# Attended rows turned by transposing DMAs, and a new order of the groups in an attention slot

### Which function is being tuned?

```python
phi_q, phi_k = relu(q @ RF), relu(k @ RF)                # per block and head (16 heads of 64)
kv = einsum('bhnr,bhnd->bhrd', phi_k, v)
out = einsum('bhnr,bhrd->bhnd', phi_q, kv)
out = out / (einsum('bhnr,bhr->bhn', phi_q, phi_k.sum(2))[..., None] + 1e-6)
x = x + out.reshape(b, n, 1024) @ W_out + b_out           # the "projection"
h = relu(x @ W1[lang] + b1[lang])                         # the adapter of the block's language
s = x + h @ W2[lang] + b2[lang]                           # the "sums"
y = (s - mean(s)) * rsqrt(var(s) + 1e-5) * gamma[lang] + beta[lang]
scores = softmax(y @ router_w)                            # the "routing": the two best of 8 experts
x = x + moe(y, scores)
```

### What does the change do?

The attended rows are split into halves as they lie (`o_rows`), and one transposing DMA for each batch, issued on SyncE's queue, writes them turned into `ot`; the eight transposes on TensorE and `o_tr` go. The projection moves into the next slot and into PSUM bank 6, which it shares with the turned outputs `y` and the routing. The adapter's sums and the normalization of a batch move from the end of one slot to the start of the next on VectorE. Within a slot the groups stand in another order on TensorE, ScalarE and VectorE; the arithmetic of the products stays. In the diff, `earlier(g, b, k)` is the batch k slots back, and `link` a wait of VectorE.

```diff
@@ buffers @@
-        ot = sb("ot", [P, 2, HP, 2, P], F16)
+        o_rows = sb("o_rows", [P, 2, 2, HD], F16)
+        ot = sb("ot", [P, 2, 2, HP, P], F16)
...
+        def turn_rows(sp, g, b):
+            A = earlier(g, b, 1)
+            if not alive(A):
+                return
+            ab = A[1] % 2
+            before_a = earlier(*A, 2)
+            if before_a:
+                wait(sp, att_mm, before_a[0], before_a[1] + 1)
+            else:
+                sp.wait_ge(fold_lo.sem, 32)
+            wait(sp, o_lo, A[0], A[1] + 1)
+            sp.dma_start(ot[:, ab].rearrange("p h k t -> p (h k) t"), o_rows[:, ab].rearrange("p h n -> p (h n)"),
+                         transpose=True).then_inc(ot_in[ab].sem, 16)
...
@@ kv_products @@
-                wait(pe, x1_done, before_b[0], before_b[1] + 1)
+                wait(pe, o_done, before_b[0], before_b[1] + 1)
                 before_c = earlier(g, b, 2)
                 if before_c:
                     wait(pe, s_done, before_c[0], before_c[1] + 1)
...
@@ att_out @@
-            wait(pe, o_lo, g, 2 * b + 2)
-            three_passes(pe, bank[3][:], [(lambda h, k=k: ot[:, b % 2, k, h, :], lambda h, k=k: wo[:, k, h, :])
+            wait(pe, ot_in[b % 2], g, b // 2 + 1)
+            before_b = earlier(g, b, 2)
+            if before_b:
+                wait(pe, exp_done, before_b[0], before_b[1] + 1)
+            three_passes(pe, bank[6][:], [(lambda h, k=k: ot[:, b % 2, h, k, :], lambda h, k=k: wo[:, k, h, :])
                                           for k in range(HP)]).then_inc(att_mm.sem, 1)
...
@@ y_transposes @@
-                wait(pe, o_lo, n1[0], 2 * n1[1] + 2)
+                wait(pe, x1_done, n1[0], n1[1] + 1)
...
@@ tensor_slot @@
             if A:
                 kv_products(pe, A)
             if Bb:
-                x1_transposes(pe, Bb)
+                att_out(pe, Bb)
+            if A:
+                attend(pe, A)
+            if heavy:
+                k_or_v(pe, g, b, 1)
             if C:
                 y_transposes(pe, C)
-            if heavy:
-                k_or_v(pe, g, b, 1)
-            if A:
-                attend(pe, A)
             if Bb:
-                adapter_h(pe, Bb)
-            if C:
-                route(pe, C)
+                x1_transposes(pe, Bb)
             if heavy and b == 0:
                 for i in range(HP):
                     q_block(pe, g, i)
+            if C:
+                route(pe, C)
             if heavy:
                 k_or_v(pe, g, b, 2)
-            if A:
-                o_transposes(pe, A, Bb)
+            if Bb:
+                adapter_h(pe, Bb)
+            if heavy:
+                k_or_v(pe, g, b, 3)
             if Bb:
                 adapter_out(pe, Bb)
             if C:
                 count(pe, C)
-            if heavy:
-                k_or_v(pe, g, b, 3)
-            if A:
-                att_out(pe, A)
...
@@ scalar_slot: the order is now first keys' high half, kv, o_rows, second keys, yt, x1t, queries, exp, first values, hf, second values, adapter's weights, stores @@
+            if A:
+                ab = A[1] % 2
+                wait(act, o_done, A[0], A[1] + 1)
+                before_a = earlier(*A, 2)
+                if before_a:
+                    wait(act, ot_in[ab], before_a[0], before_a[1] // 2 + 1)
+                act.activation(o_rows[:, ab, 0, :], o[:, ab, :], ACT.Copy).then_inc(o_hi.sem, 1)
...
-            if A:
-                wait(act, o_tr, A[0], A[1] + 1)
-                for i in range(2):
-                    act.activation(ot[:, A[1] % 2, 4 * i:4 * i + 4, 0, :], four(bank[5 + i][:]), ACT.Copy).then_inc(o_hi.sem, 1)
...
@@ vector_slot: the order is now sums and y of C, kv of A, first keys, x1 of Bb, o and o_rows of A, second keys, yt of C, x1t of Bb, queries, softmax and choice of C, first values, ht of Bb, second values, adapter's weights, places of C @@
+            if C:
+                cb = C[1] % 2
+                link(r_done, C)
+                link(ad_mm, C)
+                dve.scalar_tensor_tensor(r[:, cb, :], bank[2][:], 1.0 / WS, r[:, cb, :], ALU.mult, ALU.add).then_inc(s_done.sem, 1)
...
                 last.then_inc(o_done.sem, 1)
+                link(o_hi, A)
+                dve.tensor_tensor(o_rows[:, ab, 1, :], o[:, ab, :], o_rows[:, ab, 0, :], ALU.subtract).then_inc(o_lo.sem, 1)
+            if heavy:
+                k_lo_half(1)
+            if C:
+                link(y_copied, C)
+                dve.tensor_tensor(yt[:, 1, :], bank[6][:], yt[:, 0, :], ALU.subtract).then_inc(yt_lo.sem, 1)
...
-            if A:
-                for i in range(2):
-                    wait(dve, o_hi, A[0], 2 * A[1] + i + 1)
-                    dve.tensor_tensor(ot[:, A[1] % 2, 4 * i:4 * i + 4, 1, :], four(bank[5 + i][:]),
-                                      ot[:, A[1] % 2, 4 * i:4 * i + 4, 0, :], ALU.subtract).then_inc(o_lo.sem, 1)
...
@@ pool_slot: rstd of C moves from the end of the slot to its start @@
...
@@ run: SyncE's slot of (g, b) ends with @@
+                    if slot is sync_slot:
+                        turn_rows(eng, g, b)
```

More of the change, by code:

```diff
@@ L1237, in attention_phase @@
         o_flat = start.xg[:].rearrange("p q n -> p (q n)")
-        ot_flat = ot[:].bitcast(F32).rearrange("p a h b t -> p (a h b t)")
+        ot_flat = ot[:].bitcast(F32).rearrange("p a b h t -> p (a b h t)")
         arow_flat = arow[:].rearrange("p a e -> p (a e)")
@@ L1384, in attention_phase @@
         q_mm, k_mm, v_mm = sem("q_mm", HP), sem("k_mm", 2 * G), sem("v_mm", 2 * G)
-        kv_mm, shared_mm, o_mm, o_tr, att_mm = sem("kv_mm", G), sem("shared_mm", G), sem("o_mm", G), sem("o_tr", G), sem("att_mm", G)
+        kv_mm, shared_mm, o_mm, att_mm = sem("kv_mm", G), sem("shared_mm", G), sem("o_mm", G), sem("att_mm", G)
+        ot_in = [sem(f"ot_in{i}", G // 2, 16) for i in range(2)]
         x1_tr, h_mm, ad_mm, y_tr, route_mm, count_mm = (sem(k, G) for k in ("x1_tr", "h_mm", "ad_mm", "y_tr", "route_mm", "count_mm"))
-        q_hi, k_hi, v_hi, kv_hi, o_hi = sem("q_hi", HP), sem("k_hi", 2 * G), sem("v_hi", 2 * G), sem("kv_hi", 2 * G), sem("o_hi", 2 * G)
+        q_hi, k_hi, v_hi, kv_hi, o_hi = sem("q_hi", HP), sem("k_hi", 2 * G), sem("v_hi", 2 * G), sem("kv_hi", 2 * G), sem("o_hi", G)
         x1_hi, h_done, y_copied, exp_done, aw_hi = (sem(k, G) for k in ("x1_hi", "h_done", "y_copied", "exp_done", "aw_hi"))
-        q_lo, k_lo, v_lo, kv_lo, o_lo = sem("q_lo", HP), sem("k_lo", 2 * G), sem("v_lo", 2 * G), sem("kv_lo", 2 * G), sem("o_lo", 2 * G)
+        q_lo, k_lo, v_lo, kv_lo, o_lo = sem("q_lo", HP), sem("k_lo", 2 * G), sem("v_lo", 2 * G), sem("kv_lo", 2 * G), sem("o_lo", G)
         nrm_add, nrm_inv, o_done, x1_done, x1_lo, h_hi, h_lo = (sem(k, G) for k in ("nrm_add", "nrm_inv", "o_done", "x1_done", "x1_lo", "h_hi", "h_lo"))
@@ L1432, in sync_slot, with store_sums, store_rows @@
                     load_ct(g + 1)
-        def stores(act, t):
+        def turn_rows(sp, g, b):
[11 more added lines that the diff above has]
+                         transpose=True).then_inc(ot_in[ab].sem, 16)
+        def store_sums(act, t):
             wait(act, xo_done, t[0], t[1] + 1)
             act.dma_start(out_rows(t), xo[:, t[1] % 2, :]).then_inc(sum_out[t[1] % 2].sem, 16)
+        def store_rows(act, t):
             wait(act, y_done, t[0], t[1] + 1)
@@ L1574, in route @@
             for i, (c, (a, w)) in enumerate(itertools.product(range(CH), (*PASSES, (1, 1)))):
-                last = pe.matmul(bank[5][:, 0:8], yt[:, a, c * P:c * P + P], wr_h[:, c, w, :], start=(i == 0), stop=(i == 4 * CH - 1))
+                last = pe.matmul(bank[6][:, 0:8], yt[:, a, c * P:c * P + P], wr_h[:, c, w, :], start=(i == 0), stop=(i == 4 * CH - 1))
             last.then_inc(route_mm.sem, 1)
@@ L1648, in scalar_slot @@
                 k_hi_half(0)
-            if Bb:
-                wait(act, x1_tr, Bb[0], Bb[1] + 1)
-                act.activation(x1t[:, :, 0, :], four(bank[5][:]), ACT.Copy).then_inc(x1_hi.sem, 1)
             if A:
@@ L1656, in scalar_slot @@
                                    ACT.Copy, scale=1.0 / 16).then_inc(kv_hi.sem, 1)
+            if A:
[6 more added lines that the diff above has]
+            if heavy:
+                k_hi_half(1)
             if C:
@@ L1659, in scalar_slot @@
                 act.activation(yt[:, 0, :], bank[6][:], ACT.Copy).then_inc(y_copied.sem, 1)
-            if heavy:
-                k_hi_half(1)
             if Bb:
[L1663 to L1668, removed]
+                wait(act, x1_tr, Bb[0], Bb[1] + 1)
+                act.activation(x1t[:, :, 0, :], four(bank[5][:]), ACT.Copy).then_inc(x1_hi.sem, 1)
             if heavy and b == 0:
@@ L1674, in scalar_slot @@
                         piece_hi(act, 6 + i // CH, (i % CH,))
+            if C:
+                wait(act, max_done, C[0], C[1] + 1)
```

(103 more changed lines are left out.)

### Where does the old version spend its time?

How to read it: one execution, slowest core, us unless ns; L and a number is a source line. 1 busy time by engine, 2 the same in 40 slices (tenths; PEclk the granted TensorE clock), 3 DMA queues, 4 the chain that set the end, 5 groups by cost and what they waited for, 6 DMA issues and landing times. The chain is left out here.

```text
span 2926.9 us, 50956 instructions
## 1 busy us (share of the span) xinstructions
PE 2786.0 (95%) x19924; PEld 1614.2 (55%) x19924; DVE 1908.4 (65%) x4225; ACT 1196.2 (41%) x2324; POOL 855.3 (29%) x918
## 2 busy tenths in 40 slices
PE   6999999986999999999997499999999999999998
PEld 3444444432555555555554366666666666666665
DVE  5666666664557657566657567777676767676763
ACT  6454444442433233333323344444444444444441
POOL 2555554443125334334434111101111111111100
PEclk9999999998999999999999699999999999999999
DMA  4001110001423223223223544434353444344431
GB/s 174 30 17 42 44 44 30 15 22 59 172 76 111 86 77 119 76 88 98 91 67 111 127 94 109 105 93 117 84 121 83 109 104 108 95 96 109 98 69 15
DMA packets 190686, 247.78 MB, mean 85 GB/s; under 512 B 132304, under 2 KB 133152, under 8 KB 185712
## 3 DMA queue, kind: packets, MB, share of 16 engines
q1 hardware_dynamic: 154512, 153.99, 18.1%
q0 software_dynamic: 26720, 73.76, 11.0%
q10 hardware_dynamic: 9216, 16.78, 1.5%
HBM read 175.24 MB, written 42.34 MB: 74 GB/s over the span
## 5 line engine op out<-in xcount | busy, mean ns | idle before, releaser
L2159 PE MATMUL e_bank<-s_w,e_hh 128*128 128x512 f16 x3072 | 725.4, 379 | 1.7 <-DVE e_ys L2257 1.3
L2113 PE MATMUL e_bank<-e_xs,s_w 128*128 128x256 f16 x5376 | 655.8, 274 | 44.1 <-DMA e_xs<-e_x_rows 36.1
L2113 PEld LDWEIGHTS e_bank<-e_xs,s_w 128*128 128x128 f16 x5376 | 527.2, 98 | 192.8 <-DMA e_xs<-e_x_rows 37.8
L2159 PEld LDWEIGHTS e_bank<-s_w,e_hh 128*128 128x128 f16 x3072 | 300.0, 98 | 284.9 <-DVE e_ys L2257 3.3
L88 PE MATMUL a_bank<-s_w 128*128 128x512 f16 x1536 | 341.6, 379 | 2.0 <-DVE s_w_sum_area L1700 2.0
L1141 POOL COPY s_take<-s_slot_sb 128x4 int32<-128x4 int32 x16 | 3.9, 246 | 865.3 <-DVE e_x_rows L2095 862.3
L88 PEld LDWEIGHTS a_bank<-s_w 128*128 128x128 f16 x1536 | 145.5, 97 | 169.3 <-issue 2.4
L2245 DVE CAST e_hh<-e_hf 128x512 f16<-128x512 f32 x256 | 108.8, 425 | 152.8 <-ACT e_hf L2213 89.1
L929 POOL TENSOR_TENSOR c_acc<-c_acc,c_lagged 128x448 f32<-128x448 f32 (+6 forms) x224 | 178.5, 797 | 61.4 <-DVE c_lagged L817 40.7
L2247 DVE TENSOR_TENSOR e_hh<-e_hf,e_hh 128x512 f16<-128x512 f32 x256 | 177.2, 692 | 8.8
L88 PE MATMUL a_bank<-s_stage,s_w 128*128 128x512 f16 x768 | 176.1, 379 | 0.0
(11 more groups left out here) (279 smaller groups left out, 4641.9 us busy)
## 6 DMA issues: line engine op xcount, KB each, us to landing
s_stage<-in_experts_dram SPq DMA_DIRECT2D x128, 512.0 KB, 4.3
c_xt_in<-in_x_t_dram SPq DMA_DIRECT2D x8, 1024.0 KB, 7.8
c_x_in<-in_x_dram SPq DMA_DIRECT2D x8, 1024.0 KB, 4.9
cond_t<-c_prod_h SPq DMA_DIRECT2D x8, 1024.0 KB, 3.9
s_w<-cond_t SPq DMA_DIRECT2D x32, 256.0 KB, 4.5
a_xr<-in_x_dram SPq DMA_DIRECT2D x32, 256.0 KB, 3.8
out_dram<-a_xo ACTq DMA_DIRECT2D x32, 256.0 KB, 2.0
tokens<-a_y ACTq DMA_DIRECT2D x32, 256.0 KB, 2.1
```

Source lines behind the costliest of these rows:

```text
L2113: last = pe.matmul(out, w1[:, j, a, c, w, :], xs[:, k, b, x, c, :], start=(start and n == 0), stop=(n == 5), skip_group_check=not start)
L2159: last = pe.matmul(bank[4 + q][:], hh[:, f % 4, a, q * P:q * P + P], w2[:, f, w, :], start=(f == 0 and i == 0), stop=(f == FC - 1 and i == 2))
```

### What were the times without the change?

| | before |
|---|---|
| time, median of 3 | 2923.72 us (2921.84 to 2925.11) |
| the profiled execution: its own time | 2928.71 us |
| its span in the profile | 2926.9 us |
| granted TensorE clock, mean | 0.98 |
| TensorE busy | 2786.0 us, 95% |
| VectorE busy | 1908.4 us, 65% |
| ScalarE busy | 1196.2 us, 41% |
| GpSimd busy | 855.3 us, 29% |

### What was expected?

TensorE was taken to bound the attention stage; 24 slots at -0.87 + 2.4 + 1.0 (about +61 us), 8 first slots (+1) and three draining slots (about +8) gave 2993 us, range 2940 to 3025.

### What happened to the run time?

| | before | after |
|---|---|---|
| time, median | 2923.41 us | 3012.43 us |
| ratio after / before, 95% interval | | 1.03 [1.0288, 1.0313] |
| span of the profiled execution | 2926.9 us | 3013.3 us |
| granted TensorE clock, mean | 0.98 | 0.974 |
| TensorE busy | 2786.0 us, 95% | 2779.1 us, 92% |

The account below looks back on a forecast made before the run.

Parts of the forecast that it names:

- Transposes off TensorE: Attention stage: eight transposes of the attended rows leave TensorE, 0.87 us a slot; 32 slots could give back 28 us.
- The transposing DMAs stay hidden: SyncE's queue: over half a slot lies between the second halves and the projection, so the DMAs were expected to be hidden.
- The routing's wait: Routing on TensorE: waits for the turned outputs behind VectorE's normalizing chain, 2.4 us in each of 24 slots.
- The wait for the sums: Products of keys and values: wait for VectorE's later sums, about 4.6 us against 3.5 of cover, 1.0 us a slot.
- the groups' first slots: Eight slots where query products lie between and cover the routing: +0.1 us each, +1 us in all.
- The price of a wait is its length: TensorE's steady slots: the sum counted the two waits at their lengths alone, +2.4 and +1.0 us in 24 slots.
- The drain: Three draining slots at the end of the attention stage: the transposing DMA lies open, about +8 us.
- The other side: Attention stage: VectorE runs ahead far enough that both waits vanish, kernel at 2896 us; chance of faster 0.12.

### Why was the prediction right in its direction and its main causes, and short by 19 us?

The prediction said 2993 us, slower by 69 us; the kernel took 3012.43 us against 2923.41 before, slower by 89 us.

The main cause of the slowdown is that the new order leaves too little work of TensorE ahead of two results of VectorE. TensorE, which had run through every slot without a gap, now waits 2.06 us for the low half of the turned outputs, which its routing products read, and 1.40 us for the adapter's sums, which must have left PSUM bank 2 before the products of keys and values write it. An ordinary slot (one without a group's query products) takes 23.83 us instead of 21.04, and after the first of these waits TensorE's clock was at times at its lower level. With the routing's products put behind the first values', the first of these waits went and the kernel took 2950.94 us; with the adapter's result in another PSUM bank as well, both went and it took 2909.44 us, 103 us less and below the time before the change.

- *Transposes off TensorE, 0.87 us a slot: right.* Without the two waits a slot takes 20.20 us, 0.84 us less than before.
- *The transposing DMAs stay hidden: right.* They land 4.4 us after their issue, about 10 us before the projection reads their rows. With 30 of the 32 left out the kernel took 3011.05 us, no less than the 3012.43 with them beyond the spread of its runs.
- *The routing's wait, priced at 2.4 us from a chain of 6.5 us against 3.6 us of cover: right in its cause, and near in size partly by luck.* The working gives 6.5 - 3.6 = 2.9 us; the text says 2.6 and the sum takes 2.4, without a reason for either step. The chain took 5.64 us and the cover was 3.64 us; TensorE stood 2.06 us. The halves of 1024 columns took 1.06 and 1.23 us, less than twice a half of 512 columns (0.62 and 0.69 us), and the normalizing chain 2.1 us instead of 2.5.
- *The wait for the sums, priced at 1.0 us: right in its cause, mis-sized.* It was 1.40 us, in the groups' first slots too, so that an interval across the query products grew by 0.55 us where 0.1 was given. One wait too long and the other too short partly cancel: 2.53 us more were forecast for each of 24 ordinary slots, and 2.79 measured, where 22 slots had both waits.
- *The price of a wait is its length: this step failed.* After the longer wait the granted clock of TensorE stood at its lower level in part of the slots: in eight of them the next twelve products took 4.17 to 4.44 us instead of 2.75. This cost 13.2 us, which no term of the sum held. It went with the routing's wait, while the DMAs ran on, and it stayed when the DMAs were left out.
- *The drain (the last slots, without keys and values of a new batch), priced at 8 us because the DMA would lie open there: a loss of the right sign, from the wrong cause.* From the last products of keys and values to the expert stage it grew by 15.2 us, and by 13.6 us without the DMAs, which were not waited for. The projection comes a slot later, so two of them lie in that stretch instead of one (7.36 and 6.86 us, partly at the lower clock, against 5.35), with waits of up to 5.5 us between the last steps; this is read from the trace, and no run takes the second projection away. What a slot less of projection saves at the start (-4.7 us in the first interval between such products) was not in the sum either.
- *The other side, 2896 us if no wait appeared:* it would have needed another order and another PSUM bank for the adapter's result. The kernel without both waits came to 2909.44 us, with 14.8 us of longer drain in it.

The sum of the terms as measured: 21 slots at +2.79 and the last at +4.3, 63 us; the lower clock 13.2; the groups' first slots 4.2; the drain 15.2; the start -6.6: 89 us.

### What carries over to other kernels?

On an engine that runs without gaps, taking work off is worth its length only if every semaphore wait behind it still has cover; when groups are put in another order, write down for each wait the chain that ends it, from its first releaser on, against the work of the bounding engine that lies between. Here two waits, with 2.06 and 1.40 us too little cover, turned a gain of 0.84 us a slot into a loss of 2.79, and moving one group behind the next and one result into a bank that nobody was waiting for gave the gain back. A wait of TensorE can cost more than its length: behind eight of the 22 waits of 2.06 us the clock fell, and the next twelve products took 1.4 to 1.7 us longer.

### What did the runs show of the hardware?

TensorE's clock fell behind a wait of 2.06 us that came after eight transposes and ahead of sixteen small products: twelve products of 512 columns took up to 4.44 us instead of 2.75, at a granted clock of 0.52 in the middle of them (0.50 in the kernel without the DMAs), in 8 such groups of the changed kernel, out of 22 with such a wait. A wait of 1.40 us alone was followed by none: the kernel in which only this wait stood had no such slow group in its steady slots. With only the longer wait left (2.3 us there) it happened in 19 slots, more often than with both. The two waits differ in their place in the slot as well as in their length, and the edit that took the longer one away also put twelve products of 512 columns between the transposes and the small products; what decides whether the clock falls is left open. The Trainium skill, page "TensorE: Matmul & The Clock Gate", section "HAM oscillation — how this bites in real kernels", tells of products that start at the lower clock again and again because a wait for a DMA stands between their groups. The trace agrees in kind, with 4.44 us against 2.75; here it was 8 of 22 groups, the wait was one for VectorE and not for a DMA, and in the slot shown the clock fell when the products had begun (0.65 in the mean from 1241.40 to 1243.40, 0.52 after that).

A transposing DMA of 128x2048 f16 values within SBUF, one for each batch, landed 4.4 us after its issue in the median (4.2 to 6.0), and leaving 30 of them out changed the time by less than the runs of one kernel differ.
